# Two layers of graph attention: four batches in flight instead of two, layer 0's output transposed through DRAM and VectorE instead of TensorE, VectorE operations merged, slots written out

**Trace summary.** How to read it: one execution, slowest core, us unless ns; L and a number is a source line. 1 busy time by engine, 2 the same in 40 slices (tenths; PEclk the granted TensorE clock), 3 DMA queues, 4 the chain that set the end, 5 groups by cost and what they waited for, 6 DMA issues and landing times.

```text
span 1001.6 us, 22434 instructions
## 1 busy us (share of the span) xinstructions
PE 986.3 (98%) x6818; PEld 980.6 (98%) x6818; DVE 845.2 (84%) x2328; ACT 484.5 (48%) x1007; POOL 407.5 (41%) x557
## 2 busy tenths in 40 slices
PE   9999999999999999999999999999999999999994
PEld 9999999999999999999999999999999999999994
DVE  5888888888988889888888988889888898888877
ACT  4544535454463644645454454544635445354542
POOL 2335253352534525244352533525335252442523
PEclk9999999999999999999999999999999999999998
DMA  9602305032140412305023140311405123050000
GB/s 221 132 1 53 84 13 123 0 80 56 28 108 0 96 41 37 99 0 121 15 56 80 16 120 0 84 53 34 103 0 101 35 41 95 1 125 10 31 33 31
DMA packets 197854, 59.05 MB, mean 59 GB/s; under 512 B 170448, under 2 KB 197840, under 8 KB 197840
## 3 DMA queue, kind: packets, MB, share of 16 engines
q1 hardware_dynamic: 195728, 57.89, 25.2%
q10 hardware_dynamic: 2112, 0.98, 0.4%
HBM read 46.27 MB, written 12.58 MB: 59 GB/s over the span
## 4 chain that ended last, share of the span: by engine, by line
PE 97%; DVE 1%; issue 1%; ACT 0%; POOL 0%; POOLq 0%; DVEq 0%
PE proj L396 40%; PE proj L409 20%; PE score L420 20%; PE ctx_ps L444 13%; PE ctx_ps L375 1%; PE tr L475 1%; PE tr L375 1%; DVE pt_hi L692 0%; DVE pt_lo L696 0%; DVE p_full L686 0%; DVE wt_lo L636 0%; DVE masked L676 0%; DVE ht_lo L658 0%; DVE out_stats L755 0%; DVE stats L704 0%
## 5 line engine op out<-in xcount | busy, mean ns | idle before, releaser
L518 ACT CAST g_hi<-proj 128x512 fp32r<-128x512 f32 x192 | 112.0, 584 | 199.3 <-PE proj L396 199.3
L663 DVE TENSOR_TENSOR g_lo<-proj,g_hi 128x512 fp32r<-128x512 f32 x192 | 131.2, 683 | 74.8 <-ACT g_hi L518 74.8
L891 POOL TENSOR_TENSOR hl_lo<-hl_full,hl_hi 128x384 fp32r<-128x384 f32 x128 | 119.7, 955 | 128.6 <-DVE ht_lo L658 127.1
L876 POOL TENSOR_TENSOR std<-moments,half 128x1 f32<-128x1 f32 x128 | 70.0, 547 | 230.9 <-DVE moments L708 229.3
L396 PE MATMUL proj<-ht_lo,wl_hi 128*128 128x256 f32 x576 | 161.9, 281 | 0.0
L396 PE MATMUL proj<-ht_hi,wr_lo 128*128 128x256 f32 x576 | 161.8, 281 | 0.0
L396 PE MATMUL proj<-ht_hi,wr_hi 128*128 128x256 f32 x576 | 161.7, 281 | 0.0
L396 PE MATMUL proj<-ht_hi,wl_lo 128*128 128x256 f32 x576 | 161.6, 281 | 0.0
L396 PE MATMUL proj<-ht_hi,wl_hi 128*128 128x256 f32 x576 | 161.6, 281 | 0.0
L396 PE MATMUL proj<-ht_lo,wr_hi 128*128 128x256 f32 x576 | 161.5, 280 | 0.0
L409 PE MATMUL proj<-wt_hi,ht_hi 128*128 128x384 f32 x384 | 132.6, 345 | 0.0
(11 more groups left out here) (95 smaller groups left out, 2356.6 us busy)
## 6 DMA issues: line engine op xcount, KB each, us to landing
x_res<-in_x SPq DMA_DIRECT2D x32, 384.0 KB, 3.1
x_tiles<-in_x SPq DMA_DIRECT2D x126, 96.0 KB, 3.0
out<-y SPq DMA_DIRECT2D x31, 384.0 KB, 2.5
adj_tiles<-in_adj SPq DMA_DIRECT2D x128, 64.0 KB, 2.5
adj_stage<-in_adj SPq DMA_DIRECT2D x32, 256.0 KB, 3.1
w_stage<-in_L_gnn_W_right SPq DMA_DIRECT2D x2, 576.0 KB, 5.6
w_stage<-in_L_gnn_W_lin SPq DMA_DIRECT2D x2, 576.0 KB, 6.2
w_stage<-in_L_gnn_W_left ACTq DMA_DIRECT2D x1, 576.0 KB, 7.2
```

Source lines behind the costliest of these rows:

```text
L518: nc.scalar.copy(g["hi"][:, c, :], proj[c][:, :]).then_inc(g_hi_ready, 1)
L663: nc.vector.tensor_tensor(g["lo"][:, c, :], proj[c][:, :], g["hi"][:, c, :].bitcast(F32), ALU.subtract).then_inc(g_lo_ready, 1)
L876: nc.gpsimd.tensor_tensor(std[:, i:i + 1], moments[:, i, 1:2], half[:, i:i + 1], ALU.pow).then_inc(std_ready, 1)
L891: nc.gpsimd.tensor_tensor(hl["lo"][:, s.parity, i, 0:H], hl_full[:, i, :], hl["hi"][:, s.parity, i, 0:H].bitcast(F32), ALU.subtract).then_ ...
```

**Starting point.**

- median of 3 runs: 1004.52 us
- profiled execution, its own time: 1003.67 us
- its span: 1001.6 us
- PE busy: 986.3 us (98%), 6818 matmuls
- DVE busy: 845.2 us (84%), 2328 instructions
- ACT busy: 484.5 us (48%)
- POOL busy: 407.5 us (41%)
- chain that ended last: PE 97%, of it proj L396 40%, proj L409 20%, score L420 20%, ctx_ps L444 13%, transposes of z L375 1% + 1%
- DMA: 59.05 MB, 59 GB/s; queue q1 25.2% of 16 engines; instruction queues 0.17 MB

**Reference program.**

```python
# B, S, H, L = 32, 256, 384, 2; all float32
def reference(x, adj, W_left, W_right, W_lin, b_lin, ln_a, ln_b):
    adj_tri = jnp.triu(adj, k=1)
    diag_mask = jnp.triu(adj, k=0) - adj_tri
    h = x
    for l in range(L):
        m_left = jnp.einsum('bsh,oh->bso', h, W_left[l])
        m_right = jnp.einsum('bsh,oh->bso', h, W_right[l])
        u_left = jnp.einsum('bih,bjh->bij', h, m_left) / sqrt(H)
        u_right = jnp.einsum('bih,bjh->bij', h, m_right) / sqrt(H)
        u = u_left * adj_tri + u_left * diag_mask + u_right * jnp.swapaxes(adj_tri, 1, 2)
        e = jnp.exp(u) * adj
        attention = e / (jnp.sum(e, axis=2, keepdims=True) + 1e-10)
        ctx = jnp.matmul(attention, jnp.einsum('bsh,oh->bso', h, W_lin[l]) + b_lin[l])
        # (ctx - mean) / (std(ddof=1) + 1e-3) * ln_a + ln_b
        h = jax.nn.relu(layer_norm(ctx, ln_a[l], ln_b[l]))
    return layernorm(x + h)      # per row, eps 1e-5
```

**Change tried.**

- Four batches are in flight (a quad takes eight slots, layer 0 of all four and then layer 1 of all four).
- Layer 0's normalised output is stored to a DRAM buffer, read back in 32x32 tiles as x is, and transposed by one VectorE instruction; relu and scale then read SBUF. The six TensorE transposes per batch are gone. All loads move to two alternating staging buffers, and VectorE transposes the next slot's h in every slot.
- VectorE's split of h, the weighing and split of p, the transpose of the adjacency and the small statistics run as one instruction over all blocks. `measure` (the statistics of the output rows) moves ahead of `split_g(s, 2)`.
- All 64 slots are written out in Python, with no loop on the chip.

```diff
-PAIR = 2
-PHASES = 4
+STREAMS = 4
+PHASES = 8
+HALVES = 2
...
+        z_rows = nc.dram_tensor("z_rows", [STREAMS, S, H], F32).ap()
...
-        def run_slots(eng, slot, first, last):
-
+        def run_slots(slot, eng, first, last):
             first()
-            for phase in (0, 1):
-                slot(Slot(0, phase), at_start=(phase == 0), at_end=False)
-            with eng.Fori(0, PAIRS - 1) as pair:
...
+            for quad in range(QUADS):
+                for phase in range(PHASES):
+                    slot(Slot(quad, phase))
             last()
...
+            def write_z(s):
...
+                sp.dma_start(element(z_rows, s.stream), zy[:, s.stream]).then_inc(z_written[s.stream], 16)
+
+            def fill_z(s):
...
+                sp.wait_ge(h_t_ready, s.done(1, -1))
+                sp.wait_ge(z_written[s.stream], s.done_own(16, 16))
                 for quarter in range(QUARTERS):
...
+                    sp.dma_start(*load_tiles(z_rows, s.stream, tiles[:, s.half],
+                                             quarter)).then_inc(tiles_loaded[s.half], 16)
...
+            def slot(s):
+                prev, before, third, after = s.shift(-1), s.shift(-2), s.shift(-3), s.shift(2)
+                if exists(after) and after.layer == 0:
+                    fill_x(after)
+                    load_adj(after)
+                if exists(after) and after.layer == 1:
+                    fill_z(after)
...
+                if exists(prev) and prev.layer == 0:
+                    write_z(prev)
+                if outputs(before):
+                    store(before)
...
-            def transpose_z(s):
-
-
-                pe.wait_ge(normed_ready, s.done_batch(NS, NS))
-                pe.wait_ge(h_full_ready, s.done_batch(NH, 1 - NH))
-                for k in range(NH):
-                    for i in range(NS):
-                        last = nc.tensor.transpose(tr_bank[k][:, i * P:(i + 1) * P],
-                                                   z[:, i, k * P:(k + 1) * P], ident[:, :])
-                    last.then_inc(transposed, 1)
...
             def take_h(s):
-
+                act.wait_ge(h_t_ready, s.done(1, 1))
                 act.wait_ge(score_done, s.done(NS, -NS))
...
+                        nc.scalar.activation(ht["hi"][:, s.half, k, :], h_t[:, k, :], ACT.Relu, bias=c_col[:, k:k + 1],
                                              scale=a_col[:, k:k + 1]).then_inc(ht_hi_ready, 1)
...
+            def transpose_h(s):
+                dve.wait_ge(tiles_loaded[s.half], s.done_half(16 * QUARTERS, 16 * QUARTERS))
+                nc.vector.transpose(h_t[:, :, :].rearrange("p k s -> p (k s)"),
+                                    tiles[:, s.half].rearrange("p k s -> p (k s)")).then_inc(h_t_ready, 1)
...
+            def weigh(s):
+                dve.wait_ge(exp_ready, s.done(NS, NS))
+                nc.vector.tensor_tensor(expd[:, :, :], expd[:, :, :], adj_t[:, s.stream],
+                                        ALU.mult).then_inc(weighed_ready, NS)
+                dve.wait_ge(weighed_ready, s.done(NS, NS))
+                dve.wait_ge(ctx_done, s.done(NS, 0))
+                nc.vector.tensor_copy(pt["hi"][:, :, :], expd[:, :, :]).then_inc(p_hi_ready, NS)
+                dve.wait_ge(p_hi_ready, s.done(NS, NS))
+                nc.vector.tensor_tensor(pt["lo"][:, :, :], expd[:, :, :], pt["hi"][:, :, :].bitcast(F32),
+                                        ALU.subtract).then_inc(p_lo_ready, NS)
...
                 prev, before, nxt = s.shift(-1), s.shift(-2), s.shift(1)
...
+                if exists(prev):
                     mask_scores(prev, 1)
...
+                    weigh(prev)
+                if s.layer == 0 and not is_first(s):
+                    transpose_adj(s)
                 split_g(s, 0)
...
+                if exists(nxt):
+                    transpose_h(nxt)
                 split_g(s, 1)
...
+                if exists(prev):
+                    measure_context(prev)
+                    if prev.layer == 1:
+                        centre(prev)
                     norm_scalars(prev)
...
+                if outputs(before):
+                    measure(before)
                 split_g(s, 2)
...
+                if outputs(before):
+                    out_variance(before)
...
                 add_bias(s, 0)
...
+                if outputs(before):
+                    out_scalars(before)
+                if exists(nxt):
                     split_h(nxt)
                 add_bias(s, 1)
```

More of the change, by code:

```diff
@@ L44, with __init__ @@
 class Slot:
[L47 to L51, removed]
+    def __init__(self, quad, phase):
+        self.quad, self.phase = quad, phase
+        self.stream = phase % STREAMS
+        self.layer = phase // STREAMS
+        self.half = phase % HALVES
+        self.batch = quad * STREAMS + self.stream
     @staticmethod
@@ L285, in load_w, with load_residual, store @@
             def load_w(l, n, w):
                 sp.dma_start(w_stage[:, n], w[l].rearrange("(k p) h -> p k h", p=P)).then_inc(w_loaded[l][n], 16)
+            def load_residual(s):
+                before = s.shift(-PHASES)
+                ahead(sp, start_of(x, s.batch), before.done_layer(NS, NS))
+                sp.wait_ge(resid_ready, before.done_layer(NS, NS))
+                sp.dma_start(x_res[:, s.stream], element(x, s.batch)).then_inc(x_res_loaded[s.stream], 16)
+            def store(s):
+                ahead(sp, start_of(out, s.batch), s.done_layer(NS, NS))
+                sp.wait_ge(out_ready, s.done_layer(NS, NS))
+                sp.dma_start(element(out, s.batch), zy[:, s.stream]).then_inc(stored[s.stream], 16)
@@ L323, in load_next @@
[L323 to L346, removed]
@@ L353, in _, with last @@
+            def last():
+                store(LAST.shift(-1))
+                sp.wait_ge(last_half_ready, 1)
+                sp.dma_start(out[LAST.batch, P:S], zy[:, LAST.stream, 1]).then_inc(stored_half, 16)
+                for t in range(STREAMS - 1):
+                    sp.wait_ge(stored[t], 16 * QUADS)
+                sp.wait_ge(stored[LAST.stream], 16 * (QUADS - 1))
+                sp.wait_ge(stored_half, 2 * 16)
+            run_slots(slot, sp, first, last)
         @block.tensor
@@ new lines, in project @@
+                if c == 0 and not is_first(s):
+                    pe.wait_ge(ht_hi_ready, s.done(NH, NH))
+                    pe.wait_ge(ht_lo_ready, s.done(NH, NH))
+                for w, side in ((wr, 0), (wl, 1)):
+                    if c == 0 and s.first_quad and s.phase == STREAMS:
+                        pe.wait_ge(w_hi_ready, (2 + side + 1) * NH)
+                        pe.wait_ge(w_lo_ready, (2 + side + 1) * NH)
+                    at = side * S
+                    for k in range(NH):
+                        for a, b in PASSES:
+                            if c == 0 and is_first(s):
+                                if (a, b) == ("hi", "hi"):
+                                    pe.wait_ge(ht_hi_ready, k + 1)
+                                    pe.wait_ge(w_hi_ready, side * NH + k + 1)
+                                elif a == "lo":
+                                    pe.wait_ge(w_lo_ready, side * NH + k + 1)
+                                else:
+                                    pe.wait_ge(ht_lo_ready, k + 1)
+                            last = nc.tensor.matmul(proj[c][:, at:at + S], w[a][:, s.layer, k, c * P:(c + 1) * P],
+                                                    ht[b][:, s.half, k, :],
+                                                    start=(k == 0 and a == b), stop=(k == NH - 1 and b == "lo"))
@@ L404, in linear @@
                 pe.wait_ge(g_lo_ready, s.done(NH, i + 1))
+                if i == 0 and s.first_quad and s.stream == 0:
+                    pe.wait_ge(wt_lo_ready, NH * (s.layer + 1))
                 for k in range(NH):
-                    if i == 0:
-                        pe.wait_ge(wt_lo_ready, NH * s.layer + k + 1)
-                    for n, (a, b) in enumerate(PASSES):
-                        last = nc.tensor.matmul(proj[i][:, 0:H], ht[a][:, s.parity, k, i * P:(i + 1) * P],
+                    for a, b in PASSES:
+                        last = nc.tensor.matmul(proj[i][:, 0:H], ht[a][:, s.half, k, i * P:(i + 1) * P],
                                                 wt[b][:, s.layer, k, :],
-                                                start=(k == 0 and n == 0), stop=(k == NH - 1 and n == 2))
+                                                start=(k == 0 and a == b), stop=(k == NH - 1 and b == "lo"))
                 last.then_inc(hl_done, 1)
@@ L418, in scores @@
                 for k in range(NH):
-                    for n, (a, b) in enumerate(PASSES):
-                        last = nc.tensor.matmul(score[j][:, 0:SCORES], ht[a][:, s.parity, k, j * P:(j + 1) * P],
+                    for a, b in PASSES:
```

(162 more changed lines are left out.)

518 lines of the change are left out of this document (209 added, 309 removed).

**After the run.** Faster: a run takes 1.6% less time than it did.

The changed kernel takes 988.71 us (median of 4 runs, 987.72 to 989.91), against 1004.64 us for the kernel before (median of 4). The ratio is 0.9843, 95% interval 0.9826 to 0.986: 15.9 us faster. The profiled execution took 989.91 us, with a span of 988.2 us; it is the slowest of the four runs, so differences of spans against it can be a microsecond or two off those of the medians.

What follows compares the result with a forecast made beforehand. The prediction took TensorE to bound the kernel: 1004.5 us, less 24.6 us for the removed transposes, plus 6 us of stalls from VectorE's crowded queue, gives about 986 us, with a range of 977 to 1002 us.

Steps and rivals of the forecast that it cites:

- The removed transposes carry the gain: On TensorE, taking out six transposes per batch saves 0.77 us a batch, 24.6 us for 32 batches.
- TensorE bounds the body: TensorE is busy for 98% of the span, with body waits of a few microseconds, so time removed there shortens the kernel.
- The estimate of 0.77 us: A batch's transposes on TensorE: 1.13 us between two matmul starts, less 0.36 us for two steps without them.
- The round trip through DRAM costs nothing: Storing z to DRAM and reading it back has more than a slot of slack, with DMA a quarter busy.
- The loop costs little and writing it out brings little: TensorE shows no idle time in the body, so writing the loop out brings nothing.
- VectorE gives some back: In the 32 slots with output work, VectorE's added work stalls TensorE some 0.2 us each, 6 us in all.
- the last split of g: On VectorE in output slots, it ends near 11.3 us after the slot's start; TensorE asks at about 11.7 us.
- VectorE loses more through merging, so its sum falls: VectorE gains a 0.96 us transpose in each slot of layer 1's input, but merging small operations saves more.

**Why the prediction was right, and where its steps were off.**

Forecast were 986 us, faster; measured were 988.7 us. In what follows g stands for the projections and p for the exponentiated scores weighed by the adjacency; a slot's length is the time from the start of one context product on TensorE to the start of the next.

**The removed transposes carry the gain: right, 24.6 us forecast, 23.5 us by the slot lengths before.** The main cause of the 15.9 us is that TensorE, which bounds the kernel, no longer transposes layer 0's output. A slot without transposes took 14.80 us before; with them 15.61 or 15.46 us, so 0.73 us a batch and 23.5 us for 32 batches. With six idle transposes put back for 31 batches, the changed kernel took 1010.4 us instead of 988.7: 21.7 us by the medians, 18.3 us by the spans of the profiled executions, in which each idle set adds 0.66 us to its slot and some of it hides waits. It was then 6.4 us slower than the kernel before (1003.95 us in those runs), so the rest of the change, taken together, costs time. That TensorE bounds the body held more strictly than forecast: its waits before, 2.6 us, were all at the start and the end. The estimate of 0.77 us came from two starts in one slot and was 0.04 us too high.

**The round trip through DRAM costs nothing: right.** VectorE waited for a DMA only once, at the start of the kernel, though the data moved grew from 59.05 to 85.26 MB and the main queue's share from 25.2% to 37.4%.

**The loop costs little and writing it out brings little: the traces agree, no run tried it alone.** Slots without transposes took 14.80 to 14.83 us in the loop and 14.79 us written out, so at most 64 x 0.04 = 2.6 us; by the stretch from slot 5 to slot 62 it is 1.2 us. The written-out code moved 0.87 MB in 53 packets on one instruction queue instead of 0.11 MB in 7. The Trainium skill, in "Runtime: NRT & Kernel Launch", section "Instruction fetch mechanics", says that straight code is fetched in sequence by the engine's sequencer while it executes, mostly hidden. The trace agrees: TensorE shows no idle time for it in slots of 14.79 us.

**VectorE gives some back: right that its queue is crowded in the slots with output work, wrong in where TensorE waits and in half of the cause.** The forecast spread 0.2 us over 32 slots and feared the last split of g, which it had ending 11.3 us after the start of the second masking, 0.4 us before TensorE asks for it. It ended after 10.5 us, and TensorE asked at 11.1 us. The waits all stood ahead of the context product, for p, and were uneven: 0.08, 0.09 and 0.57 us in three slots of each eight, with about 0.08 us more after each. The longest comes after the first slot of the eight that has both output work and the transpose of the adjacency; that these two together make it the longest was not tried. That the total came out near, 6 us forecast and 7.2 us measured, is luck: the cause named next was not in the sum.

**"VectorE loses more through merging, so its sum falls": the sum did fall, and that was the wrong quantity.** This step failed, though the forecast time came out near. VectorE's busy time fell from 845.2 to 780.7 us, but the merged weighing of p must wait for the second of two exponentials, and leaves VectorE idle for 0.55 us in each slot, in the very stretch on which TensorE waits: 3.5 us from the second masking to p instead of 2.9 us. With the weighing alone put back into two blocks, the kernel took 981.8 us, every slot from 5 to 62 was 14.79 or 14.80 us, and VectorE was busy 12.3 us longer than in the changed kernel. The hole hurts only because the queue is full: with the merge kept and one of two output statistics left out (0.5 us of VectorE work per output slot), the kernel took 982.8 us. The Trainium skill, in "VectorE: DVE Perf Modes", section "The TRN2 errata — SBUF-src ops pay a fixed extra latency per instruction", says that, of operations that read SBUF, one on a large tile pays a fixed latency once where many on small tiles pay it each time. The trace agrees on that: the weighing, cast and split took 1.83 us of mean durations merged against 2.30 us in blocks. The 0.47 us saved is less than the 0.55 us of idle time that merging brought.

**The start and the tail were left out of the sum.** Up to slot 4 the changed kernel loses 2.6 us, beyond what the missing transposes give: the transposes of the linear weights W_lin for layer 1 moved into slots that TensorE bounds (1.0 us), where in slot 0 their absence only lengthened a wait, and a new wait for p stands ahead of the second context product (1.6 us). With the weighing in two blocks 1.1 us of the 2.6 us was gone. These sizes are from single executions, and the first context product alone starts between 30.7 and 31.9 us in kernels that are the same up to it. In the tail, the residual and statistics of the batch before stood ahead of the last masking, and TensorE idled 2.4 us. With them behind it, the last context product started 2.2 us sooner, and in the profiled execution the end came as much sooner after the context product of slot 62, but the kernel's 987.2 us (986.6 to 989.2) can't be told from 988.7 us. With 23.5 us gained, 7.2 us of waits, 2.6 us at the start and about 1.5 us in the tail lost, the sum leaves 12.2 us for the profiled execution; its span fell by 13.4 us, and the slightly faster plain slots account for the rest (1.2 us). Forecast was a gain of 18.6 us. Of the 5.2 us between that and the spans, 4.1 us are the start and the tail; the transposes and the waits are 1.1 and 1.2 us off, and the plain slots give 1.2 us back. By the medians the forecast was 2.7 us too low.

**What to carry to other kernels.**

Work taken from the engine that bounds the kernel is worth its distance between starts, read as the length of a slot with it less a slot without it. When another engine is nearly as full, look at where its idle holes stand, not at its busy sum: merging two instructions saves their fixed cost, but if the halves come from another engine one after the other, the merged one waits for the second and loses the overlap. To tell a full queue from a long path, take some unrelated work out of the queue and see whether the wait goes.

**What was not expected of the hardware.**

A VectorE instruction on 128x2 elements (`out_shift`) took 0.96 us in 23 of its 32 times, while GpSimd added an offset, and about 0.16 us in the others. The masking's 128x128 addition took 1.04 us beside a GpSimd subtraction and 0.37 us in the same slot when that pair was ending; its median is 0.29 us. From the timeline of the changed kernel, GpSimd beside the rows at 504.50 and 507.30 us shown above:

```profile
504.43 2.78 POOL L853 TENSOR_TENSOR zy<-zy,c_row 128x384 f32<-128x384 f32 x2
507.18 1.88 POOL L833 TENSOR_TENSOR hl_lo<-hl_full,hl_hi 128x384 fp32r<-128x384 f32 x2
```

VectorE with nothing beside it, in the tail:

```profile
981.27 0.15 DVE L725 SCALAR_TENSOR_TENSOR out_shift<-out_moments,out_inv 128x2 f32<-128x2 f32 x1
```

Both slowed instructions read two operands from SBUF. The Trainium skill, in "SBUF — State Buffer", section "SBUF: two separate sides", says that VectorE instructions with two SBUF inputs and GpSimd instructions that read SBUF lock a shared port pair for a whole instruction, and the other waits. The durations here fit that; no run tried it alone. 0.8 us of the full queue in three of every four slots with output work is of this kind.

After TensorE's idle time ahead of the last context product its granted clock was lower. Over the 14 us from the start of that product it was 0.62 in the changed kernel (974 to 988 us), against 0.74 with the last slot's order changed (971 to 985 us). The first nine matmuls took 0.49 to 0.66 us, most of them 0.53, instead of 0.34 us, and most started 0.32 us apart instead of 0.18 us, which is the lower of the two levels (1.2 and 2.4 GHz). With the idle time cut from 2.45 to 0.23 us, all of them took 0.34 us after the first. In the other kernels, after 2.44 us of idle time with the weighing in two blocks, nine matmuls ran at the lower level; after 2.44 us with the idle transposes put back, the first four ran at the full level and the rest at the lower; after 2.00 us with half of the output statistics left out, all ran at the full level. That last kernel reached its end 12.75 us after the start of the product, and the changed kernel after 14.15 us, so at this place the lower clock costs about 1.4 us.
